# First cross-attention: values as weights, two column halves, probabilities normalised on GpSimd

### What is the reference?

```python
# x [32,128,128] -> ln, ctx [32,77,96] -> xn (layernorms); two heads of 64
q = ln @ Wq.T
kv = concat([xn @ Wkv.T, ln @ Wlkv.T], axis=1)   # 77 + 128 keys per item
qn = rmsnorm(q) * SCALE;  kn = rmsnorm(k)
attn = softmax(where(mask, qn @ kn.T, -big))     # per head, 128 x 205
out = (attn @ v) @ Wo.T + bo                     # added to x
```

### What does the change do?

- The values become the weights of the matmul (64 columns of a head) and the transposed probabilities stream through; each head's result lands in its own half of the partitions of one bank, already in the layout the output projection reads. The four transposes per group and the columns of ones go away.
- ScalarE's exponential also accumulates the row sum; VectorE inverts it, and GpSimd multiplies the 128 x 410 probabilities by it before they are transposed. Three buffers instead of two hold them.
- The context's gain is multiplied into its weights once, its shift becomes a 97th row of the weights against a row of ones, and the affine per group goes away.
- The order on all engines is four slots per step, one per tile; the token normalising runs two groups ahead, and GpSimd's work on the feed-forward weights is spread between tiles of steps 1 to 6.

The core of the diff:

```diff
-        cT = sb("cT", [DC, B * SC])
+        cT = sb("cT", [DC + 1, B * SC])
...
-        wkvT = sb("wkvT", [DC, 2 * D])
+        wkvT = sb("wkvT", [DC + 1, 2 * D])
+        wkv_raw = sb("wkv_raw", [DC, 2 * D])
+        shift_col = sb("shift_col", [DC, DC + 1])
...
-        c0 = part([DC, 2, CTOK])
         qh = [part([D, HEADS, TOK]) for s in range(2)]
         keys = [part([D, GT, KEYS]) for s in range(2)]
         qms = part([128, GT, HEADS])
         fq = [part([128, GT, HEADS]) for s in range(2)]
-        VL = [part([128, GT, HEADS, DH + 1]) for s in range(2)]
-        VC = [part([SC, GT, HEADS, DH + 1]) for s in range(2)]
+        VL = [part([128, GT, D]) for s in range(2)]
+        VC = [part([SC, GT, D]) for s in range(2)]
         mx = part([128, GT, HEADS])
         nb = part([128, GT, HEADS])
-        P = [part([128, HEADS, KEYS]) for p in range(2)]
+        P = [part([128, HEADS, KEYS]) for p in range(3)]
         PTL = [part([128, HEADS, 128]) for p in range(2)]
         PTC = [part([SC, HEADS, 128]) for p in range(2)]
+        den = part([128, GT, HEADS])
         rden = part([128, GT, HEADS])
-        On = [part([128, GT, D]) for s in range(2)]
         OT = part([D, TOK])
...
+        def probs(n, j):
+            return P[(GT * n + j) % 3]
...
+            def probs_normalised(n, j):
+                pool.wait_ge(sig("rden_ready"), tile_count(n, j))
+                p = probs(n, j)
+                pool.tensor_tensor(p, p, rden[:, j, :].unsqueeze(2).to_broadcast([128, HEADS, KEYS]), ALU.mult
+                                   ).then_inc(sig("p_ready"), 1)
...
+            for n in range(NG):
+                for j in range(GT):
+                    probs_normalised(n, j)
+                    if j == 3:
+                        if n + 1 < NG:
+                            add_output_bias(n + 1)
+                    elif n == 1:
+                        block_divided(j)
+                    elif n == 2:
+                        block_rounded(j)
+                    elif n == 3:
+                        block_restored(j)
+                    elif n == 4:
+                        tern_divided(j)
+                    elif n == 5:
+                        tern_bounded_below(j)
+                    elif n == 6:
+                        tern_bounded_above(j)
...
+            pe.wait_ge(sig("w0_copied"), 5)
+            mm(PS[1][0:DC + 1, 256:512], lhsT=shift_col[:], rhs=wkv_raw[:], start=True, stop=True
+               ).then_inc(sig("w0T_ready"), 1)
...
-            def context_keys(m, slot):
-                pe.wait_ge(sig("c0_ready"), m + 1)
+            def context_keys(m):
                 if m >= 1:
                     pe.wait_ge(sig("qms_ready"), m)
-                mm(bA[1][:, 0:CTOK], lhsT=wkvT[:, 0:D], rhs=c0[:, slot, :], start=True, stop=True
+                mm(bA[1][:, 0:CTOK], lhsT=wkvT[:, 0:D], rhs=cT[:, m * CTOK:(m + 1) * CTOK], start=True, stop=True
...
             def probs_transposed(n, j):
-                pe.wait_ge(sig("exp_done"), tile_count(n, j))
-                before = (j - 1) % GT
-                if j >= 1:
-                    pe.wait_ge(sig("ptl_copied"), tile_count(n, before))
-                    pe.wait_ge(sig("ptc_copied"), tile_count(n, before))
-                elif n >= 1:
-                    pe.wait_ge(sig("ptl_copied"), tile_count(n - 1, before))
-                    pe.wait_ge(sig("ptc_copied"), tile_count(n - 1, before))
+                pe.wait_ge(sig("p_ready"), tile_count(n, j))
+                if tile_count(n, j) > 1:
+                    pe.wait_ge(sig("ptl_copied"), tile_count(n, j) - 1)
+                    pe.wait_ge(sig("ptc_copied"), tile_count(n, j) - 1)
+                p = probs(n, j)
                 for h in range(HEADS):
-                    tp(bPT[:, h * 128:(h + 1) * 128], P[j % 2][:, h, 0:S], ident[:])
-                    last = tp(bPT[0:SC, 256 + h * 128:384 + h * 128], P[j % 2][:, h, S:KEYS], ident[:])
+                    tp(bPT[:, h * 128:(h + 1) * 128], p[:, h, 0:S], ident[:])
+                    last = tp(bPT[0:SC, 256 + h * 128:384 + h * 128], p[:, h, S:KEYS], ident[:])
                 last.then_inc(sig("pt_ready"), 1)
             def weighted_values(n, s, j):
@@ -593,98 +623,95 @@
                 pe.wait_ge(sig("ptc_copied"), tile_count(n, j))
                 if j == 0:
                     pe.wait_ge(sig("vc_copied"), n + 1)
-                if j >= 1:
-                    pe.wait_ge(sig("on_ready"), tile_count(n, j - 1))
-                elif n >= 1:
-                    pe.wait_ge(sig("on_ready"), tile_count(n - 1, 3))
+                    pe.wait_ge(sig("vl_copied"), n + 1)
+                    if n >= 1:
+                        pe.wait_ge(sig("ot_copied"), n)
                 for h in range(HEADS):
-                    o = bO[:, h * (DH + 1):(h + 1) * (DH + 1)]
-                    mm(o, lhsT=PTL[j % 2][:, h, :], rhs=VL[s][:, j, h, :], start=True, stop=False)
-                    last = mm(o, lhsT=PTC[j % 2][:, h, :], rhs=VC[s][:, j, h, :], start=False, stop=True)
+                    mm(bO[h * DH:(h + 1) * DH, j * 128:(j + 1) * 128], lhsT=VL[s][:, j, h * DH:(h + 1) * DH],
+                       rhs=PTL[j % 2][:, h, :], start=True, stop=False)
+                for h in range(HEADS):
+                    last = mm(bO[h * DH:(h + 1) * DH, j * 128:(j + 1) * 128], lhsT=VC[s][:, j, h * DH:(h + 1) * DH],
+                              rhs=PTC[j % 2][:, h, :], start=False, stop=True)
                 last.then_inc(sig("o_ready"), 1)
-            def heads_transposed(n, s):
-                pe.wait_ge(sig("on_ready"), tile_count(n, 3))
-                pe.wait_ge(sig("vl_copied"), min(n + 3, NG))
-                for j in range(GT):
-                    last = tp(bA[0][:, j * 128:(j + 1) * 128], On[s][:, j, :], ident[:])
-                last.then_inc(sig("ot_ready"), 1)
             def output_projection(n):
-                pe.wait_ge(sig("ot_copied"), n + 2)
+                pe.wait_ge(sig("ot_copied"), n + 1)
                 pe.wait_ge(sig("q_scaled"), min(n + 3, NG))
                 for j in range(GT):
                     last = mm(bA[3][:, j * 128:(j + 1) * 128], lhsT=OT[:, j * 128:(j + 1) * 128], rhs=woT[:],
                               start=True, stop=True)
                 last.then_inc(sig("y_ready"), 1)
-            def step(n, s, prev=True, cur=True, front=True):
-                if prev:
-                    probs_transposed(n - 1, 3)
-                    weighted_values(n - 1, 1 - s, 2)
-                if cur:
-                    scores(n, s, 1)
+            def step(n, s):
+                prev, front = n >= 1, n + 1 < NG
+                scores(n, s, 1)
                 if front:
                     x_transposed(n + 1)
-                    context_keys(n + 1, 1 - s)
+                    context_keys(n + 1)
                 if prev:
                     weighted_values(n - 1, 1 - s, 3)
                 if front:
                     stream_keys(n + 1)
                     context_key_norms(n + 1)
-                if cur:
-                    probs_transposed(n, 0)
+                probs_transposed(n, 0)
+                scores(n, s, 2)
                 if front:
                     stream_key_norms(n + 1)
-                if cur:
-                    scores(n, s, 2)
-                if front:
                     queries(n + 1)
+                weighted_values(n, s, 0)
+                probs_transposed(n, 1)
+                scores(n, s, 3)
+                if front:
                     stream_values(n + 1)
-                if cur:
-                    probs_transposed(n, 1)
-                    scores(n, s, 3)
-                if prev:
-                    heads_transposed(n - 1, 1 - s)
-                if cur:
-                    weighted_values(n, s, 0)
-                if front:
-                    context_values(n + 1, 1 - s)
+                weighted_values(n, s, 1)
+                if front:
+                    context_values(n + 1)
                 if prev:
                     output_projection(n - 1)
-                if cur:
-                    probs_transposed(n, 2)
-                    weighted_values(n, s, 1)
+                probs_transposed(n, 2)
                 if front:
                     query_norms(n + 1)
                     scores(n + 1, 1 - s, 0)
-            pe.wait_ge(sig("w0_copied"), 4)
+                weighted_values(n, s, 2)
+                probs_transposed(n, 3)
+            pe.wait_ge(sig("w0_copied"), 7)
             pe.wait_ge(sig("head_means_ready"), 2 * HEADS)
             pe.wait_ge(sig("bo_all_ready"), 1)
             pe.wait_ge(sig("cT_ready"), CB)
+            pe.wait_ge(sig("consts_ready"), 4)
             pe.sem_inc(sig("y_ready"), 1)
-            step(-1, 1, prev=False, cur=False)
-            step(0, 0, prev=False)
-            for n in range(1, NG - 1):
+            x_transposed(0)
+            context_keys(0)
+            stream_keys(0)
```

(195 more changed lines are left out.)

76 lines of the change are left out of this document (41 added, 35 removed).

### What does the profiler show before the change?

The page is one execution under the profiler, slowest core; times in us unless marked ns, Lnnn a source line. Parts: engine busy times, 40 slices in busy tenths (PEclk is TensorE's granted clock), DMA queues, the critical chain, the costliest instruction groups (busy, mean ns, idle before and its releaser), DMA issues.

```text
span 496.6 us, 6653 instructions
## 1 busy us (share of the span) xinstructions
PE 348.6 (70%) x2045; PEld 251.2 (51%) x2045; DVE 389.4 (78%) x1030; ACT 308.9 (62%) x536; POOL 113.6 (23%) x137
## 2 busy tenths in 40 slices
PE   0569899999999936667676789887599850000597
PEld 0437777988898822333333667675344310000297
DVE  6867767878787648999999448888458799989973
ACT  2476456668666546777778655655377998665161
POOL 2121494101120023333339176520000000100000
PEclk9998889999999965665657599999589995555699
DMA  6730000000000000000000000000000000000023
GB/s 148 167 91 2 0 1 2 0 2 2 1 1 3 1 0 0 2 0 1 1 0 2 0 2 1 1 1 1 0 2 0 0 0 0 0 0 0 1 66 106
DMA packets 16185, 7.54 MB, mean 15 GB/s; under 512 B 4948, under 2 KB 16022, under 8 KB 16151
## 3 DMA queue, kind: packets, MB, share of 16 engines
q1 hardware_dynamic: 15111, 6.59, 5.2%
q10 hardware_dynamic: 1040, 0.52, 0.4%
HBM read 5.02 MB, written 2.10 MB: 14 GB/s over the span
## 4 chain that ended last, share of the span: by engine, by line
PE 39%; DVE 35%; issue 13%; ACT 10%; POOL 1%; DMA 1%; POOLq 0%; DVEq 0%; ACTq 0%
PE bank L905 6%; PE bank L931 5%; PE bank L571 3%; DVE arena L1634 3%; DVE arena L1638 3%; DVE scratch L1591 3%; DVE bst L1506 2%; DVE umaxs L1849 2%; DVE arena L1866 2%; DVE xh L1428 2%; PE bank L512 2%; PE bank L603 2%; PE bank L619 2%; PE bank L602 2%; PE bank L555 1%
## 5 line engine op out<-in xcount | busy, mean ns | idle before, releaser
L938 PE MATMUL bank<-wgT,wuT 128*128 128x512 bf16 x16 | 5.4, 514 | 57.2 <-DVE arena L1902 57.2
L1334 ACT ACTIVATE scratch<-arena,magic_cols,scales 128x1536 f32<-128x1536 f32 x14 | 23.0, 1665 | 23.8 <-DVE scales L1804 9.9
L447 POOL PARTITION_ALL_REDUCE amax<-pmax x5 | 3.3, 655 | 139.6 <-DVE pmax L1890 40.1
L1065 ACT ACTIVATE arena<-bank 128x256 f32<-128x256 f32 x32 | 12.3, 384 | 35.3 <-PE bank L588 35.3
L734 PE MATMUL bank<-wdT,arena 128*128 128x128 bf16 x128 | 18.2, 291 | 21.0 <-ACT arena L1162 14.9
L938 PEld LDWEIGHTS bank<-wgT,wuT 128*128 128x128 bf16 x16 | 1.9, 125 | 61.0 <-issue 60.4
L1141 ACT ACTIVATE arena<-bank,arena 128x512 f32<-128x512 f32 x32 | 21.9, 683 | 16.1 <-PE bank L711 15.9
L1291 ACT ACTIVATE arena<-bank 128x512 f32<-128x512 f32 x48 | 26.8, 592 | 7.7 <-PE bank L905 7.7
L1151 ACT ACTIVATE arena<-arena,magic_cols 128x512 f16<-128x512 f32 x32 | 25.9, 809 | 7.3 <-DVE arena L1649 7.3
L1055 ACT ACTIVATE arena<-bank,arena 128x205 f32<-128x205 f32 x64 | 29.8, 522 | 0.4 <-DVE arena L1467 0.4
L571 PE MATMUL bank<-arena 128*128 128x205 f32 x128 | 30.0, 359 | 0.0
(11 more groups left out here) (240 smaller groups left out, 1188.2 us busy)
## 6 DMA issues: line engine op xcount, KB each, us to landing
out_x<-X SPq DMA_DIRECT2D x8, 256.0 KB, 2.3
X<-in_x SPq DMA_DIRECT2D x3, 512.0 KB, 5.4
X<-in_x ACTq DMA_DIRECT2D x1, 512.0 KB, 5.6
scratch<-in_ctx SPq DMA_DIRECT2D x2, 231.0 KB
scratch<-in_ctx SPq DMA_DIRECT2D x1, 462.0 KB
XT<-in_L_ffn_w_gate SPq DMA_DIRECT2D x1, 256.0 KB, 5.1
XT<-in_L_ffn_w_up SPq DMA_DIRECT2D x1, 256.0 KB, 5.4
XT<-in_L_ffn_w_down SPq DMA_DIRECT2D x1, 256.0 KB, 5.2
```

What stands on the lines that cost most here:

```text
L1334: f(tmp[s], GATE[:, :, bass.ds(n * TOK, TOK)], ACT.Identity, bias=MC, scale=scale).then_inc(sig(name), 1)
```

### What were the times without the change?

| | kernel before |
|---|---|
| median of three runs | 496.9 us |
| profiled execution, its own time / its span | 498.42 us / 496.6 us |
| busy in the span: TensorE, VectorE, ScalarE, GpSimd | 348.6, 389.4, 308.9, 113.6 us |
| start of the first TensorE transposes of group 0, end of the last output projection | 28.2 us, about 179 us |
| spacing on TensorE: scores of one tile (L571, L574), transposes of one tile's probabilities (L587, L588) | 0.75, 0.44 us |
| spacing on TensorE: transposes of a group's tokens (L496), keys of its context (L504), two passes | 0.45, about 0.55 us |
| VectorE per tile: maximum and negated product (L1461, L1467) | 0.57 + 0.16 us |
| VectorE: context affine (L1438), product of a tile with its inverse sums (L1486), sum's reciprocal (L1484) | 1.07, 0.29, 0.17 us |
| VectorE per group: residual (L1495), moments (L1506, L1392), copy of a tile's context probabilities (L1476) | 0.69, 1.2, 0.41 us |
| GpSimd, 128 x 512 product (L336) | 1.28 us |

### What did the forecast say?

TensorE was taken to bound the first cross-attention (16.75 us a group). Seven groups at 18.1 us (serial) or 16.7 (side by side), about 4 us back at the ends, give 502 or 493; partial overlap with GpSimd slowing: 499, 80% range 488 to 508.

### Did it help?

Slower: a run takes 1.9% more time than it did.

The changed kernel takes 506.4 us (median of four runs, 503.7 to 507.1), against 496.9 us for the kernel before (median of four here, 492.7 to 497.0): a ratio of 1.019, with a 95% interval of 1.014 to 1.024. Its profiled execution took 507.06 us with a span of 505.3 us. Busy over the span are TensorE 339.3 us (348.6 before), VectorE 376.0 (389.4), ScalarE 316.9 (308.9) and GpSimd 142.7 (113.6).

What follows compares the result with a forecast made beforehand.

Steps and rivals of the forecast that it cites:

- the ends: Start and drain of the first cross-attention: about 4 us back, from the group at 60 to 78 us and the drain.
- TensorE sets the pace and must not wait: First cross-attention: TensorE busy 16.69 of a steady group's 16.75 us; its work must shrink and nothing may make it wait.
- The values: Weighted values of a tile on TensorE: from 0.84 us to 0.88 one after the other, or 0.44 side by side.
- The serial case: Column halves of the value matmuls one after the other: 0.88 us a tile, period 18.1 us, kernel 502 us.
- The wait behind VectorE's run: TensorE waits for tile 3's context copy: VectorE needs 4.6 us, TensorE has 3.0 of work; 1.6 us a group, or 2.0.
- GpSimd slowing VectorE's normalising: GpSimd's two passes beside VectorE's run may slow the normalising, which took 2.16 us, not 1.00, behind unbroken GpSimd work.
- The other side: Halves overlap fully, VectorE's run not slowed: period 16.5 us, better ends, kernel 490 us; chance of faster 0.38.
- full overlap: Both column halves of the value matmuls side by side: 0.44 us a tile, period 16.7 us, kernel 493 us.

### Why was the prediction right, and where it was not?

**The main cause.** The change made the first cross-attention slower because its new order puts VectorE's residual, normalising and moments between the maximum of a group's first scores and the copy that TensorE needs for the last tile's values: 4.1 us in one run on VectorE, against some 2.8 us of work that TensorE has in that time. Moving the normalising and the moments elsewhere in VectorE's order, and nothing else, brought the period from 18.1 to 16.8 us and the kernel from 506.4 to 498.3 us. Of these 8.2 us, 6.3 are the five periods; the profiled start came 2.1 us earlier as well, which that edit does not touch.

**The forecast.** 499 us, slower, with a range of 488 to 508; measured were 506.4 us. The direction and the reason were right, and the time lies near the upper end. The size was not: the forecast had the change cost 2 us, with 0.54 on slower, and it cost 9.5. Most of the difference is at the ends, where 4 us were to come back; 3.9 did, and 5.9 were lost at the start.

**TensorE sets the pace and must not wait: right.** It was busy for 16.69 of 16.75 us before. After, it has about 1.4 us less to do in a group, loses 2.8 us to waits counted from start to start (2.0 us as the rows count idle time), and the group is longer by 1.35 us.

**The values, between 0.44 and 0.88 us a tile depending on overlap of the column halves: right as a range.** They take 0.59 us. Taking them one head after the other left 0.60 us. The serial case, whose period of 18.1 us is the one measured, was therefore not the case that came.

**The wait behind VectorE's run: right in place, a little large.** The run was priced at 4.6 us and took 4.1; the wait at 1.6 us and took 1.0 of idle time, which was 1.2 to 1.3 us by starts. Part of it comes earlier than I said, at the token transposes, because the same run also holds the normalising that those need. With 0.59 us a tile, the way of the prediction gives 16.75 - 0.44 - 4 x 0.25 = 15.3 us of work, less the 2.8 us that fall beside the run, plus 4.6: about 17.1 us a group.

**The step that failed: only one wait was looked for.** The other 0.9 us of idle time a group, 1.3 from start to start, is a wait of TensorE for the scaled keys and queries, which the prediction did not have. VectorE scales them only after copying tile 1's context probabilities, that copy waits for ScalarE's copy, and ScalarE does the square of the queries (0.58 us) first. With that square put behind the copy, and nothing else, the wait for the keys fell from 0.54 us to 0.20 and 0.32 in two groups looked at, the period from 18.1 to 17.6, and the kernel took 502.8 us. Two errors nearly cancelled in the period of 18.1: values that were cheaper than serial, and a wait that was missing. The sum then took seven groups at the longer period; in the profiles four periods lost 1.37 us each.

**The ends, expected to give back 4 us: wrong, and where right, not by the way that was given.** The prediction had the group from 60 to 78 us slow because the normalising stood right ahead of the transposes, and the drain relieved of a transpose and the division. By the starts of the same rows in the two profiles, 3.1 us do come back between groups 1 and 2 and 0.8 in the drain. But the 3.1 us fit the clock of one execution: in the profile of the kernel before TensorE was granted 0.51 from 58.8 to 65.3 us, behind 1.86 us in which it stood for the normalising, and an estimate of what that cost is 3.2 us. The prediction read that stretch's 18.0 us, not its clock of 0.84; that the sizes agree is partly luck.

Against that, the prologue and the first step lose 5.9 us, which the prediction put at nothing. Ahead of group 0 it is 3.75 us. About 2 us of them are the row of ones that GpSimd writes at 12.95 us, during which a VectorE operation of 0.17 us took 2.02. In two other kernels with the same prologue (one with VectorE's run moved, one with the value matmuls in another order) VectorE began that operation 0.08 and 0.13 us ahead of the row of ones; it took 0.17 us, and the first normalising began at 28.06 and 27.91 us and not at 30.14. So this is a loss of some executions and not of all. The next 2.1 us, between groups 0 and 1, are VectorE taking the moments of a quarter of the items ahead of the first maximum: with them moved, the two groups stand 15.5 us apart and not 17.6, at the lower clock for a while in both. With both places altered, the kernel took 502.5 us.

**GpSimd slowing VectorE's normalising: it did not happen here.** The four normalisings of a group took 1.03 us in the changed kernel, while GpSimd stood idle at that time (its bias addition had ended, its next product was not ready). With GpSimd's product cut to one column, the period was still 17.9 us.

**The other side, 490 us with full overlap and no slowing: wrong as a way for this kernel.** It took a period of 16.5 us, where the prediction's own sum for full overlap has 16.7, with VectorE's run not slowed and still in place; and 16.5 with 4 us back would make 491. The side itself was there: with the normalising and moments moved, ScalarE's square behind its copy and the two places of the prologue altered, the same operations take 491.8 us, at 16.33 us a group.

**Still open.** Why four matmuls with weights of 64 columns take 0.59 us for eight records, neither the 0.88 of eight passes of 0.11 nor half of it; and what the folded affine's additional row costs by itself, for which ScalarE computes the first deviations only at 29.56 us. Where no collision held VectorE up, the first normalising still began 0.85 to 1.0 us later than in the kernel before. Neither was run alone.

### What carries over to other kernels?

When the pacing engine is full, price a reordering by walking every engine's fixed order for a whole step and asking at each wait what stands ahead of it; one wait found is no reason to stop, and the next one downstream adds to it. Work that nobody waits for (residual, moments, normalising for a later group) belongs into the holes of its engine, not behind the operation that releases the next tile: here that alone was worth 1.27 us in every group, 6 us of 506. A saving that the total does not show may still be there: after the waits were taken out, the slower kernel was 1% faster than the one it replaced. And before a difference of a few microseconds between two profiles is given to an edit, look whether it already stands ahead of the first place that the edit touches: here starts 2 to 3 us apart came without any edit to the prologue.

### What did the runs show of the hardware?

- A long GpSimd operation holds up some of VectorE's, even where it touches a single partition. A product of 77 x 8 took 2.02 us for 0.17 beside the 2.15 us fill of one row, and a 77 x 768 product with two SBUF inputs took 2.26 us for 0.95 beside the penalties of the mask. The Trainium skill, GPSIMD Engine Reference, Key points, says that GpSimd shares its SBUF interfaces with VectorE and contends with instructions in a 2-port mode or with two SBUF inputs; the second row agrees with that, while the first has one input, and no row shows its mode.
- Two things narrow it. It depends on what GpSimd does: two 77 x 768 operations with two SBUF inputs ran their usual 0.95 us each inside the same fill, in the profile with VectorE's run shortened (at 13.41 and 14.29 us; the fill from 13.29 to 15.47). And it depends on who begins: VectorE's product that began at 24.66, 24.44 and 25.09 us in three profiles, after the penalties had begun, ended 0.80 to 0.81 us after them each time, while with the prologue altered it began 0.42 us ahead of them, took 0.95, and the penalties took 2.63 us for 2.23.
- The same appears where the normalising was moved beside GpSimd's product and bias addition: four took 2.62 us instead of 1.11. TensorE has no wait behind it in that group.

```profile
124.79 2.62 DVE L1465 TENSOR_SCALAR xh<-X,moments,rstd 128x128 f32<-128x128 f32 x4
124.96 0.89 POOL L348 TENSOR_TENSOR arena<-arena 128x410 f32<-128x410 f32 x1 [3.33 <-DVE arena L1511]
125.81 1.26 POOL L341 TENSOR_TENSOR X<-X,bo_all 128x512 f32<-128x512 f32 x1
```

- Eight float32 passes with weights of 64 columns, each streaming 128 columns, take 0.59 us, where eight with weights of 77 columns or more take 0.88 us. The Trainium skill, TensorE: Matmul & The Clock Gate, Measured speedup vs the span model, gives 2.38 times for three column tiles of 32 with 512 columns streamed. Here the gain over 0.88 us is 1.5 times, and it is the same whether the halves alternate or not (0.59 and 0.60 us); whether it comes from tiles running side by side is not shown.
- TensorE's granted clock fell to its lower level (0.5 of full speed, 1.2 GHz) at another place in each profile, or not at all: in the kernel before from 38.4 to 41.9 and from 58.8 to 65.3 us (busy for 1.07 of the 2.8 us ahead of the second), in the kernel after from 47.6 to 50.2 (busy for 1.6 of the 4 us from 44 to 48), with the prologue altered from 40.5 to 43.0, and in four other kernels nowhere between 38 and 80 us. Groups 0 and 1 of the changed kernel's order stand 17.6 us apart with such a stretch and 16.2 to 16.7 without it, so one costs about 1 to 1.5 us.
